# Extra columns between the rounds of the second product, an earlier turn back, and x loaded and doubled first

**Profiler page.** The page is one execution under the profiler, slowest core; times in us unless marked ns, Lnnn a source line. Parts: engine busy times, 40 slices in busy tenths (PEclk is TensorE's granted clock), DMA queues, the critical chain, the costliest instruction groups (busy, mean ns, idle before and its releaser), DMA issues.

```text
span 1150.7 us, 42492 instructions
## 1 busy us (share of the span) xinstructions
PE 1066.2 (93%) x16477; PEld 668.4 (58%) x16477; DVE 930.1 (81%) x1555; ACT 653.5 (57%) x1680; POOL 71.6 (6%) x131
## 2 busy tenths in 40 slices
PE   6599999999999976998999999999879899999995
PEld 4365666666666654655666666666456565555553
DVE  5998999999999964876878778787479767677676
ACT  1577687787878753322332323323257678788684
POOL 1400000000000000100110101101111100000000
PEclk9899999999999988999999999999989999999998
DMA  8999999999999505787889898988560396444301
GB/s 239 299 353 306 352 362 358 362 363 355 365 357 366 183 12 158 233 270 247 267 282 302 277 305 275 297 288 259 110 120 2 72 217 125 93 92 91 69 1 23
DMA packets 267025, 261.92 MB, mean 228 GB/s; under 512 B 26284, under 2 KB 266964, under 8 KB 266964
## 3 DMA queue, kind: packets, MB, share of 16 engines
q1 hardware_dynamic: 266964, 261.16, 74.7%
HBM read 232.28 MB, written 27.53 MB: 226 GB/s over the span
## 4 chain that ended last, share of the span: by engine, by line
PE 60%; DVE 28%; issue 6%; ACT 3%; SPq 1%; DMA 1%; DVEq 0%; POOL 0%; ACTq 0%; POOLq 0%
PE ps L471 17%; DVE at L978 16%; PE ps L513 15%; PE ps L659 8%; PE ps L691 7%; PE ps L693 7%; DVE hT L986 7%; PE ps L526 4%; PE ps L450 1%; DMA nat<-in_adj 1%; ACT work L736 1%; SPq L281 1%; PE ps L464 1%; PE ps L497 1%; DVE tv L1002 1%
## 5 line engine op out<-in xcount | busy, mean ns | idle before, releaser
L978 DVE STREAM_TRANSPOSE at<-nat 128x1024 f32<-128x1024 f32 x390 | 447.7, 1209 | 25.0 <-PE ps L526 24.7
L471 PE MATMUL ps<-nat,ez 128*64 128x256 f32 x3200 | 368.2, 389 | 17.9 <-ACT ps L755 8.0
L471 PEld LDWEIGHTS ps<-nat,ez 128*64 128x64 f32 x3200 | 234.6, 140 | 138.6 <-issue 26.7
L513 PE MATMUL ps<-at,tv 32*64 32x512 f32 x1280 | 301.2, 598 | 0.0
L513 PE MATMUL ps<-at,xT 32*64 32x512 f32 x3840 | 298.9, 598 | 0.0
L883 ACT ACTIVATE at<-ps 128x512 int16<-128x512 f32 (+1 forms) x480 | 218.4, 530 | 67.9 <-PE ps L693 67.6
L1234 DVE CAST wr<-at 128x512 fp32r<-128x512 bf16 (+1 forms) x480 | 173.6, 398 | 67.8 <-ACT at L883 51.3
L777 ACT ACTIVATE work<-at 128x1280 bf16<-128x1280 f32 x154 | 193.3, 1256 | 0.5
L513 PEld LDWEIGHTS ps<-at,xT 32*64 32x64 f32 x3840 | 123.7, 133 | 103.9 <-issue 102.9
L766 ACT ACTIVATE xT<-tv 32x128 f32<-32x128 f32 x480 | 147.5, 307 | 37.2 <-DVE tv L1108 31.6
L659 PE MATMUL ps<-wr,s 128*128 128x512 f32 (+1 forms) x480 | 133.7, 387 | 3.3 <-DVE wr L1234 3.3
(11 more groups left out here) (129 smaller groups left out, 698.5 us busy)
## 6 DMA issues: line engine op xcount, KB each, us to landing
nat<-in_adj SPq DMA_DIRECT2D x390, 512.0 KB, 6.8
mask_t<-hT SPq DMA_DIRECT2D x80, 320.0 KB, 6.3
nat<-mask_t SPq DMA_DIRECT2D x64, 320.0 KB, 6.7
at<-mask_t SPq DMA_DIRECT2D x16, 320.0 KB, 10.5
xa<-in_x SPq DMA_DIRECT2D x5, 256.0 KB, 3.7
ez<-xb SPq DMA_DIRECT2D x16, 80.0 KB, 2.2
out_x<-xa SPq DMA_DIRECT2D x16, 80.0 KB, 2.0
W<-in_L_gnn_W_u SPq DMA_DIRECT2D x2, 16.0 KB, 2.3
```

The costliest lines, as they stand in the source:

```text
L471: return mm(tacc[h * F:(h + 1) * F, 0:PW], ez[:, k, :], nat[:, k, :], start=opens, stop=(k >= K - 2), skip_group_check=True)
L513: last = mm(hacc[h * F:(h + 1) * F, q * BANK:(q + 1) * BANK], x_of_quadrant(par_, q, x, j), cols[:, h, :, :], start=(first and c == 0), st ...
L978: V.transpose(quad[par_][:, :, GK * grp:GK * (grp + 1), :].rearrange("p c k a -> p k c a"), nat[:, GK * grp:GK * (grp + 1), :].rearrange(" ...
```

**Timings so far.**

| What | Value |
|---|---|
| Median of 3 runs | 1147.77 us (1144.22 to 1152.26) |
| Profiled execution, its time and its span | 1152.41 us, span 1150.7 us |
| Busy TensorE, VectorE, ScalarE, GpSimd | 1066.2, 930.1, 653.5, 71.6 us |
| First pass, 180 to 270 us: busy TensorE, VectorE | 89.58, 87.97 us |
| Second pass, 640 to 740 us: busy TensorE, VectorE | 99.67, 82.39 us |
| One panel of the first pass, wide columns (L513), TensorE busy | 7.45 us |
| The first mask of two panels that follow each other | starts at 211.16 and 229.28 us |
| First product's end, start and length of the clearing of `tacc`, in one panel of the first pass | about 226.0; 227.32 and 0.36 us |

**Computes.**

```python
# layer 0: e = x mixed with W_u (first 2048 rows) or W_i, scaled by diag and par
h = adj @ (adj.T @ e)
x = ln(x + (ln(h) * gamma + beta + x))        # needs 2x + beta
# layer 1
deg = adj.sum(axis=0) + 1; dinv = rsqrt(deg)
z = dinv[:, None] * (x @ W1)
x = ln(x + relu(dinv[:, None] * (adj.T @ z + z) + b1))
# layer 2
x = ln(x + (1 - 0.1 * x - 0.01 * sum(x * (adj @ x), axis=1)))
# layer 3: weights by the rank of each nonzero of a row, then w @ (x @ W3) + b3, and ln
```

**Change tried.** The extra columns of block i are issued after the round `EXTRA_AT[i]` instead of after all rounds, and the turning back after round 1 instead of 3. VectorE reads the sum `tv` before the masks. In the first panel it makes e group by group between the transposes. All of x is loaded first; the small weights and factors go out on ScalarE's queue. GpSimd doubles x and adds beta block by block, as soon as beta is there.

```diff
-    BACK_AT = 3
+    BACK_AT = 1
+    EXTRA_AT = [1, 4, 4, 5, 5, 6, 6, 7]
@@ sync @@
-            load_x(0)
-            sp.wait_ge(made_zero, 1)
-            load_weight(0, W_u, in_Wu)
-            load_x(1)
...
-            for b in range(3, NB):
+            for b in range(NB):
                 load_x(b)
...
@@ gpsimd @@
+            pool.wait_ge(in_beta, 16)
             for b in range(NB):
+                blk = slice(b * KB, (b + 1) * KB)
                 pool.wait_ge(in_x[b], 16)
-            pool.wait_ge(in_late, 16 * 8)
-            pool.tensor_scalar(xb[:, :, :], xa[:, :, :], 2.0, None, ALU.mult).then_inc(u_ready, 1)
...
+                pool.tensor_scalar(xb[:, blk, :], xa[:, blk, :], 2.0, None, ALU.mult).then_inc(u_ready, 1)
+                pool.wait_ge(u_ready, 2 * b + 1)
+                pool.tensor_tensor(xb[:, blk, :], xb[:, blk, :],
...
@@ tensor, second_half @@
                 for c in range(C):
-                    quad_adds(s, par_, c, first, False)
+                    last = quad_adds(s, par_, c, first, False)
+                    if c == BACK_AT:
+                        pe.wait_ge(tacc_clear[s], back_of + 1)
+                    blocks = [i for i in range(C) if EXTRA_AT[i] == c]
+                    if c == EXTRA_AT[1]:
+                        pe.wait_ge(back_clear[s], back_of + 1)
+                    if blocks:
+                        last = extra_adds(s, par_, blocks, first, False)
                     if c == BACK_AT:
                         back_turned(s, back_of)
-                pe.wait_ge(back_clear[s], back_of + 1)
-                extra_adds(s, par_, first, False).then_inc(quad_used[s], 1)
+                last.then_inc(quad_used[s], 1)
@@ scalar @@
+            act.wait_ge(made_zero, 1)
+            for w, semaphore, i in ((W_u, in_Wu, 0), (W_i, in_Wi, 1)):
+                for h in range(2):
+                    act.dma_start(W2[h * F:(h + 1) * F, i, h * F:(h + 1) * F], w).then_inc(semaphore, 16)
...
+            act.dma_start(rows[:, 1, :], beta.rearrange("(a n) -> a n", a=1).broadcast_to([P, F])).then_inc(in_beta, 16)
@@ vector, first_panel @@
-                turn_quads(0, p, par_, range(TAKE))
+                if isinstance(p, int) and p == 0:
+                    for b in range(NB):
+                        make_e(b)
+                        if b >= 2:
+                            turn_quads(0, p, par_, range(b - 2, b - 1))
+                    turn_quads(0, p, par_, range(NB - 2, TAKE))
+                else:
+                    turn_quads(0, p, par_, range(TAKE))
                 take(0, p)
-                turn_quads(0, p, par_, range(TAKE, NG))
-                wait_alone(dve, quad_ready[0], (p + 1) * NG)
-                masks(p, par_, 0)
+                after = NG - 1 if isinstance(p, int) and p == 0 else NG
+                turn_quads(0, p, par_, range(TAKE, after))
                 dve.wait_ge(back_done[0], p + 1)
...
                 V.tensor_reduce(tv[par_][:, :, :].rearrange("p j (g i) -> p j g i", g=2), back_halves, AX_X,
                                 ALU.add).then_inc(tv_ready[0], 1)
-                for m in range(1, NM):
+                turn_quads(0, p, par_, range(after, NG))
+                wait_alone(dve, quad_ready[0], (p + 1) * NG)
+                for m in range(NM):
                     masks(p, par_, m)
```

More of the change, by code:

```diff
@@ L140, in resnorm_kernel @@
         in_late = sem("in_late")
+        in_beta = sem("in_beta")
+        ident_ready = sem("ident_ready")
         made_zero = sem("made_zero")
@@ L297, in _ @@
                 load(0, grp)
-            for i, v in enumerate((gamma, beta, b1, b3)):
+            for i, v in ((0, gamma), (2, b1), (3, b3)):
                 sp.dma_start(rows[:, i, :], v.rearrange("(a n) -> a n", a=1).broadcast_to([P, F])).then_inc(in_late, 16)
+            sp.wait_ge(made_zero, 1)
             for i, w in enumerate((W1, W3)):
@@ L355, in _ @@
             pool.memset(W2[:, :, :], 0.0).then_inc(made_zero, 1)
-            pool.memset(ident[:, :], 0.0).then_inc(consts, 1)
+            pool.memset(ident[:, :], 0.0).then_inc(ident_ready, 1)
+            pool.wait_ge(ident_ready, 1)
+            pool.affine_select(out=ident[:, :], in_=ident[:, :], compare_op=ALU.not_equal, fill=1.0,
+                               base=0, pattern=[[-1, P]], channel_multiplier=1).then_inc(ident_ready, 1)
             pool.memset(center[:, :], -1.0 / F).then_inc(consts, 1)
@@ L359, in _ @@
             pool.memset(rest[:, :], -STEP).then_inc(consts, 1)
-            pool.wait_ge(consts, 4)
-            pool.affine_select(out=ident[:, :], in_=ident[:, :], compare_op=ALU.not_equal, fill=1.0,
-                               base=0, pattern=[[-1, P]], channel_multiplier=1).then_inc(consts, 1)
+            pool.wait_ge(consts, 3)
             pool.affine_select(out=upto[:, :], in_=upto[:, :], compare_op=ALU.is_ge, fill=0.0,
@@ L369, in _ @@
                                base=0, pattern=[[1, P]], channel_multiplier=-1).then_inc(consts, 1)
-            pool.wait_ge(consts, 7)
+            pool.wait_ge(consts, 5)
             pool.memset(center[0:F, F:P], 0.0).then_inc(consts, 1)
             pool.memset(center[F:P, 0:F], 0.0).then_inc(consts, 1)
-            pool.wait_ge(consts, 9)
+            pool.wait_ge(consts, 7)
             pool.affine_select(out=center[:, :], in_=center[:, :], compare_op=ALU.not_equal, fill=1.0 - 1.0 / F,
@@ L381, in _ @@
                                base=0, pattern=[[-1, P]], channel_multiplier=1).then_inc(consts, 1)
+            pool.wait_ge(in_beta, 16)
             for b in range(NB):
+                blk = slice(b * KB, (b + 1) * KB)
                 pool.wait_ge(in_x[b], 16)
-            pool.wait_ge(in_late, 16 * 8)
-            pool.tensor_scalar(xb[:, :, :], xa[:, :, :], 2.0, None, ALU.mult).then_inc(u_ready, 1)
[L387 to L390, removed]
+                pool.tensor_scalar(xb[:, blk, :], xa[:, blk, :], 2.0, None, ALU.mult).then_inc(u_ready, 1)
+                pool.wait_ge(u_ready, 2 * b + 1)
+                pool.tensor_tensor(xb[:, blk, :], xb[:, blk, :],
+                                   rows[:, 1, :].rearrange("p (a f) -> p a f", a=1).broadcast_to([P, KB, F]),
+                                   ALU.add).then_inc(u_ready, 1)
+            pool.wait_ge(in_late, 16 * 7)
             pool.wait_ge(v_ready[0], NB)
@@ L516, in quad_adds, with extra_adds @@
                 return last
-            def extra_adds(s, par_, first, last_panel):
-                for c in range(C):
+            def extra_adds(s, par_, blocks, first, last_panel):
+                for c in blocks:
                     j, x = divmod(c, XS)
@@ L562, in last_adds @@
                 par_ = buf(s, NP - 1)
-                extra_adds(s, par_, False, True).then_inc(bank_done[s], 1)
+                extra_adds(s, par_, range(C), False, True).then_inc(bank_done[s], 1)
                 for c in range(C):
@@ L602, in turn_group @@
                 if s == 0 and i == 0:
+                    pe.wait_ge(consts, 10)
                     pe.wait_ge(centerg_ready, 1)
@@ L620, in turn_group @@
                     last.then_inc(hg_back, 1)
-            pe.wait_ge(consts, 12)
+            pe.wait_ge(ident_ready, 2)
             turn_x(0, 0, 0, xa, bank_of(0))
@@ L646, in _ @@
                     first_group(1, 0, grp, True)
-                pe.wait_ge(in_late, 16 * 8)
+                pe.wait_ge(in_late, 16 * 7)
                 project_x(1, b, norm_bank(b), 2)
@@ L808, in main_out @@
                     ins.then_inc(hT_ready[s], 2)
-            act.wait_ge(consts, 12)
+            act.wait_ge(made_zero, 1)
+            for w, semaphore, i in ((W_u, in_Wu, 0), (W_i, in_Wi, 1)):
+                for h in range(2):
+                    act.dma_start(W2[h * F:(h + 1) * F, i, h * F:(h + 1) * F], w).then_inc(semaphore, 16)
+                if i == 0:
+                    act.dma_start(dg[0:KU, :], diag_u.rearrange("(k p) -> k p", p=P)).then_inc(in_factors, 16)
+                    act.dma_start(dg[KU:K, :], diag_i.rearrange("(k p) -> k p", p=P)).then_inc(in_factors, 16)
+                    for n, v in enumerate((par_u, par_i)):
+                        act.dma_start(par[:, 2 * n:2 * n + 2],
+                                      v.rearrange("(a n) -> a n", a=1).broadcast_to([P, 2])).then_inc(in_factors, 16)
+            act.dma_start(rows[:, 1, :], beta.rearrange("(a n) -> a n", a=1).broadcast_to([P, F])).then_inc(in_beta, 16)
+            act.wait_ge(ident_ready, 2)
             for b in range(NB):
@@ L945, in _ @@
             dve.wait_ge(in_factors, 16 * 4)
+            dve.wait_ge(made_zero, 1)
             link(V.tensor_tensor(sm[:, 6, 0:1], par[:, 0:1], par[:, 1:2], ALU.mult))
@@ L956, in bank, with make_e @@
                 return hacc[:, b * BANK:(b + 1) * BANK].rearrange("p (n f) -> p n f", n=KB)
-            for b in range(NB):
+            def make_e(b):
                 dve.wait_ge(xw_done[0], b + 1)
@@ L1003, in first_panel @@
```

(10 more changed lines are left out.)

**Predicted.** VectorE was taken to set the end of the start, and TensorE, busy 89.58 of 90 us, with VectorE close behind, to bound the first pass. 1147.8 - 12 (start) - 3.5 (panels) gave about 1132 us, range 1121 to 1143.

**Effect.** The kernel takes 1133.83 us (median of 4 runs, 1130.13 to 1136.48) beside 1146.88 us for the kernel before (4 runs). The profiled execution took 1131.42 us, with a span of 1129.7 us.

The account below looks back on a forecast made before the run.

Parts of the forecast that it names:

- The main cause: First panel's four masks: VectorE seems to stand still while GpSimd doubles x; 15.05 us against about 6, so 9 us.
- TensorE's start on the second panel: Start of the kernel: TensorE starts the second panel only at 39.26 us, behind the sum that waits for the first mask.
- The start as a whole: Start of the kernel: masks freed from GpSimd, earlier adjacency loads and interleaved transposes together save 12 us.
- The term that missed: Start: adjacency loads about 4 us earlier and transposes between groups of e; VectorE's queue keeps perhaps 3 us.
- The panels: Steady panels of both adjacency passes: spreading saves up to about 0.19 us each; half counted over 38 panels, 3 to 4 us.
- The reason given: Steady panels: extra columns fall from 2.05 us toward 1.86 when spread; reading the sum earlier removes VectorE's 0.4 us gap.
- the earlier turning back: Panels: turning back after round 1 should not stall TensorE; its scratch bank is cleared about 1.7 us after the first product.
- The sum: Whole kernel: 1147.8 us less 12 for the start and 3.5 for the panels, about 1132 us.
- The strongest way to end otherwise: Panels: wide-narrow switching or waiting for the cleared bank costs TensorE 0.35 us each, about 1149 us; within 1% got 0.28.

**Why the prediction was right in its main cause, and where it missed.**

**The main cause: VectorE's masks no longer stand still for GpSimd.** In the kernel before, GpSimd doubled x in two operations of 6.67 and 6.70 us, just as VectorE wrote the first panel's four masks. The masks then took 15.05 us instead of the 5.70 of the changed kernel. With the early doubling by blocks alone put into the kernel before, the masks took 5.8 us and the kernel 1140.43 us beside 1148.67 (ratio 0.9935, 0.9914 to 0.9957). With the doubling alone put back late into the changed kernel, the masks took 16.11 us, VectorE copied the second panel's first product out at 57.20 us and not at 47.18, and the kernel took 1143.29 us instead of 1133.83. The prediction named this cause and gave it 9 us; the masks became 9.35 us shorter.

The Trainium skill, SBUF — State Buffer, section "Who interferes with whom", says that GpSimd shares a port pair with VectorE's operations in a two-port mode, that whichever starts first holds the pair for its whole instruction, and that the other blocks fully. The trace of the kernel before agrees, though no run shows in which mode the mask ran: the first mask, begun at 32.73 us, ended at 38.40, which is 1.34 us after GpSimd's first operation ended at 37.06, and the next three ended at 48.04, which is 4.2 us after its second ended at 43.84.

**The way it acted.** The prediction also pointed to TensorE's start on the second panel at 39.26 us, behind a sum that waited for the first mask. That start was no price of its own as long as the masks were slow. With the changes to the panels alone TensorE began at 32.57 us, and the second panel's copy still came at 56.72 us, because VectorE was still in its masks until 47.47.

**The start as a whole: 12 us forecast, 10.1 measured at the second panel's copy.** The term that missed is the 3 us that the earlier adjacency loads and the transposes between the groups of e were to add to the 9. The loads were issued 3.3 us earlier, but the first panel's copy came only 0.8 us earlier (29.07 us against 29.89), and 9.35 us from the masks and 0.8 make up the 10.1. VectorE had become the limit there: before, it waited 3.46 us for TensorE ahead of this copy; after, its transposes run on until the copy. It also began later. With the small loads on its own queue ScalarE was issuing them until 6.58 us and made its first copy of x at 7.97 us instead of 6.78, and VectorE's first operation for e came at 11.68 us instead of 10.50. With the small loads left where they were and only the doubling moved, the two came at 6.80 and 10.52 us. With the doubling put back late the second panel's copy came at 57.20 us against 57.30 before, so the other changes of the start won nothing beside the collision. Behind the early doubling they are worth some more: with the whole start changed the second panel's copy came at 46.95 us, with only the doubling moved at 49.18, and the kernels took 1136.55 and 1140.43 us, with overlapping intervals.

By the sixth panel more is won than the forecast held a term for: 12.2 us (135.67 against 123.51), of which four shorter panels make 0.4, and 11.7 us with only the start changed (123.98). TensorE's mean granted clock between the second and the sixth copy was 0.96 in the kernel before, and 0.96 or 0.97 in the two others with the late doubling; in all four kernels with the early doubling it was 1.00, each in its one profiled execution. That the whole comes near the 12 us forecast is therefore partly luck. What the clock gave is not settled: with the early doubling as the only change it was 1.00 as well, and the sixth copy came 8.2 us earlier, hardly more than the 8.1 of the second.

**The panels: 3 to 4 us forecast from 0.1 us a panel.** A steady panel went from 18.14 to 18.04 us in the first pass and from 18.16 to 18.04 in the second, and 38 panels of 0.11 us give 4.2 us. The changes to the panels alone took 1144.31 us beside 1148.67 (ratio 0.9965), 4.0 us. The reason given, that TensorE's extra columns cost less when spread and that VectorE's gap has to go as well, was shown in part. Spreading the extra columns made the panel shorter: with them together again, and all else as changed, it lasted 18.14 us. Reading the sum earlier and turning back earlier did nothing by themselves, as TensorE was then still busy 89.75 of 90 us; with the spread it is busy 90.00. Whether the spread needs them was not tested, as no kernel had the spread with the sum left behind the first mask. As the prediction said, the earlier turning back did not stall TensorE. In the timing the spread alone could not be seen: 1133.12 us with the columns together, 1133.83 with them spread.

**The sum.** 10.1 us and 4.2 us make 14.3; the ratio 0.9881 gives 13.6 us, and 15.5 was forecast. The two profiled executions lie further apart, at spans of 1150.7 and 1129.7 us, as the one of the kernel before is the slowest of its four; so the sum does not check the time to the microsecond.

**The strongest way to end otherwise**, that switching between wide and narrow matmuls costs TensorE 0.35 us a panel, did not happen: the panel became 0.1 us shorter.

**What to carry to other kernels.**

When an instruction of VectorE takes several times its usual length, look at GpSimd's row for the same moment before looking at data or semaphores; a preparatory operation of GpSimd can cost little at one time and most of its length at another. Here 13.4 us of it made the masks 10.4 us longer when late, while in the three kernels with the whole start changed and the doubling early the first panel's copy came at 28.59 to 29.07 us, beside 28.68 with it late. Put long GpSimd operations where VectorE does what they do not block. They were also cut into pieces here, but what the pieces alone are worth was not tested. Loads that are issued earlier are worth little until the engine that uses the data is free for them.

**What was not expected of the hardware.**

The collision is one of operations, not of the engine. While GpSimd's operation of 6.67 us ran (30.27 to 36.94 us, in the changed kernel with the doubling late), a transpose at 30.46 us took 1.24 us as elsewhere, and only the mask at 31.84 stood still. In the changed kernel GpSimd's pieces also met VectorE's additions of two SBUF tensors. These took 1.01, 1.13 and 0.85 us at 12.41, 14.53 and 21.51 us, but 0.69, as without GpSimd, at 19.05 us in the midst of a piece that ran from 18.39 to 19.87; what decides between these was not found. The multiplication that reads PSUM stayed between 0.65 and 0.69.

Narrow matmuls that fill one block cost slightly more here than the same matmuls between wide ones: 0.11 us a panel, for the 128 narrow ones of its row. What of a matmul's work is hidden there was not measured by itself.
